# A graph attention kernel: k and v as float32 in the table and the picks, one float32 matmul a column in place of three bf16 ones

**Profiler page.** One profiled execution on the slowest core, in us unless ns is written; L12 is line 12 of the kernel. 1 busy time (PEld: TensorE's weight loads), 2 busy tenths in 40 slices (PEclk: granted clock), 3 DMA queues, 4 the chain that ended last, 5 costly groups with the idle time before them and its releaser, 6 DMA issues.

```text
span 1911.9 us, 60145 instructions
## 1 busy us (share of the span) xinstructions
PE 1557.1 (81%) x19628; PEld 1469.4 (77%) x19629; DVE 1510.0 (79%) x3658; ACT 1154.6 (60%) x2254; POOL 1056.3 (55%) x969
## 2 busy tenths in 40 slices
PE   2863887878878887887856999999999999999990
PEld 1742777777777777777756999999999999999990
DVE  2778777777777777777726888888888888888887
ACT  1451554544454444454436888888888888888871
POOL 4240777777777777777772444444444444444440
PEclk9665998989988899999888999999999999999995
DMA  9321888888888888888878777776777767777741
GB/s 351 110 89 57 311 313 309 313 297 316 302 304 313 307 310 310 298 308 307 312 277 283 223 220 223 225 224 218 225 220 223 226 216 225 223 220 224 221 145 50
DMA packets 202551, 470.78 MB, mean 246 GB/s; under 512 B 41920, under 2 KB 74944, under 8 KB 196058
## 3 DMA queue, kind: packets, MB, share of 16 engines
q1 hardware_dynamic: 149100, 291.36, 49.5%
q0 software_dynamic: 47040, 164.33, 22.0%
q10 hardware_dynamic: 6384, 14.75, 2.0%
HBM read 281.07 MB, written 202.00 MB: 253 GB/s over the span
## 4 chain that ended last, share of the span: by engine, by line
PE 50%; DMA 18%; issue 10%; DVE 10%; POOL 6%; ACT 3%; ACTq 2%; SPq 1%; DVEq 0%; POOLq 0%
DMA sorted_rows<-work 16%; PE meta L1135 12%; PE sum_bank L1135 11%; PE two_a L1153 6%; PE two_b L1153 6%; POOL sorted_rows L598 6%; PE one_c L1143 3%; PE one_d L1143 3%; PE two_a L1058 2%; PE two_b L1058 2%; ACTq L807 2%; ACT work L846 1%; DVE work L1408 1%; DMA work<-sorted_local 1%; PE one_d L1099 1%
## 5 line engine op out<-in xcount | busy, mean ns | idle before, releaser
L598 POOL DMA_INDIRECT sorted_rows<-work x588 | 637.5, 1084 | 208.1 <-issue 188.9
L655 POOL TENSOR_TENSOR work<-work 128x576 f32<-128x576 f32 x312 | 362.9, 1163 | 498.6 <-ACT work L888 498.6
L897 ACT ACTIVATE work<-work 128x768 f32<-128x768 bf16 x312 | 401.9, 1288 | 0.0
L1058 PE MATMUL two_a<-work 128*128 128x192 bf16 x2352 | 249.5, 261 | 117.8 <-DVE work L1369 115.7
L1058 PEld LDWEIGHTS two_a<-work 128*128 128x128 f16 x2352 | 201.7, 103 | 129.0 <-DVE work L1369 69.6
L1135 PE MATMUL meta<-work 128*128 128x100 f32 x1872 | 242.2, 279 | 43.2 <-issue 37.5
L1135 PEld LDWEIGHTS meta<-work 128*128 128x128 f32 x1872 | 220.7, 191 | 61.1 <-issue 61.1
L1058 PE MATMUL two_b<-work 128*128 128x192 bf16 x2352 | 248.8, 260 | 0.0
L1512 DVE TENSOR_REDUCE work<-work 128x24 f32<-128x576 f32 x312 | 235.0, 753 | 10.8
L1135 PE MATMUL sum_bank<-work 128*128 128x100 f32 x1872 | 241.5, 279 | 0.4 <-DVE acc L1486 0.2
L1135 PEld LDWEIGHTS sum_bank<-work 128*128 128x128 f32 x1872 | 220.9, 191 | 1.1 <-issue 1.0
(11 more groups left out here) (237 smaller groups left out, 2777.1 us busy)
## 6 DMA issues: line engine op xcount, KB each, us to landing
work<-sorted_rows SPq DMA_DIRECT2D x624, 294.0 KB, 3.0
work<-sorted_local SPq DMA_DIRECT2D x49, 1152.0 KB
work<-kv_table SPq DMA_DIRECT2D x196, 144.0 KB
sorted_rows<-pad_rows ACTq DMA_DIRECT2D x7, 2058.0 KB, 20.5
sorted_rows<-work POOLq DMA_INDIRECT x588
kv_table<-work SPq DMA_DIRECT2D x12, 576.0 KB, 3.4
work<-in_x SPq DMA_DIRECT2D x12, 192.0 KB, 3.7
out<-acc SPq DMA_DIRECT2D x4, 576.0 KB
```

Of the source, the lines that this page charges most:

```text
L598: pool.indirect_dma_start(out=rows_dram, out_offset=bass.IndirectOffsetOnAxis(ap=place_now[:, u, b:b + 1], axis=0), in_=payload[:, u, b * ...
L655: pool.tensor_tensor(now[:, :, 0:D].rearrange("p c (h f) -> p c h f", h=HEADS), blk[:, k, :, :, D:2 * D].rearrange("p m c (h f) -> p (m c) ...
L897: act.activation(hot_f[:, k % HOTF], hot[:, k % HOTS].rearrange("p n c -> p c n"), ACT.Copy).then_inc(hotf_made[k % PSEM], 1)
L1058: mm = pe.matmul(to, picked[:, u % 2, k * P:(k + 1) * P], window[:, u, :, n, :], start=(n == 0), stop=(n == 2))
```

**Timings so far.**

- time, median of 3 (lowest to highest): 1917.65 us (1916.2 to 1920.17)
- profiled execution: time, span: 1913.69 us, 1911.9 us
- PE, DVE, ACT, POOL busy share of the span: 81%, 79%, 60%, 55%
- 600 to 1000 us: PE, DVE, ACT, POOL busy: 320.19, 285.32, 195.69, 311.80 us of 400
- 600 to 1000 us: granted PE clock, DMA share: 0.91, 0.87
- 1100 to 1500 us: PE, DVE, ACT, POOL busy: 379.67, 354.77, 328.01, 172.04 us of 400
- 1100 to 1500 us: granted PE clock, DMA share: 1.00, 0.71

**Computes.**

```python
q = (embeds[rows] @ qW).reshape(e, HEADS, dh)
k = (embeds[cols] @ kW).reshape(e, HEADS, dh)
v = (embeds[cols] @ vW).reshape(e, HEADS, dh)
scores = jnp.clip(jnp.einsum('ehd,ehd->eh', q, k), -10.0, 10.0)
exp_s = jnp.exp(scores)
norms = jax.ops.segment_sum(exp_s, rows, num_segments=nvar)[rows]
w = exp_s / (norms + 1e-08)
res = jax.ops.segment_sum(w[:, :, None] * v, rows, num_segments=nvar).reshape(nvar, d)
return embeds + res          # then layernorm(x + this); rows = src, cols = dst
```

**Change tried.** k and v are no longer split: the table holds 192 float32 words a row in place of 576 bf16 values, the window is read as float32, the 0/1 matrix `picked` is float32 in place of fp16, and one float32 matmul a block stands for three bf16 ones. q is split in three as before, now straight into `q3`, without the copy that moved it there. The subtractions and copies of the split work on q alone. The path `slow` on GpSimd, which this input doesn't take, gathers float32 rows directly. Some buffers of the prologue lie elsewhere in SBUF.

```diff
-    kv3 = nc.dram_tensor("kv3_table", (NTAB, 3 * 2 * D), BF16).ap()
+    kv_dram = nc.dram_tensor("kv_table", (NTAB, 2 * D), F32).ap()
...
-        picked, at = share(at, [2, NCH * P], F16)
+        picked, at = share(at, [2, NCH * P], F32)
...
-        window, at = share(at, [QUAD, 2, 3, D], BF16)
+        window, at = share(at, [QUAD, 2 * D], F32)
...
             for t in range(TI):
                 pool.wait_ge(mid_made, t + 1)
-                pool.tensor_tensor(parts3[:, t % 2, :, :, 2], rest[:, t % 2], parts3[:, t % 2, :, :, 1], ALU.subtract
-                                   ).then_inc(low_made, 1)
+                of = slice(t * TSLOT, (t + 1) * TSLOT)
+                pool.tensor_tensor(q3[:, of, 2], rest[:, t % 2], q3[:, of, 1], ALU.subtract).then_inc(low_made, 1)
...
-                sp.wait_ge(low_made, t + 1)
-                sp.dma_start(kv3[t * TSLOT * P:(t + 1) * TSLOT * P, :].rearrange("(s p) w -> p s w", p=P),
-                             parts3[:, t % 2, :, 0:2].rearrange("p s x a d -> p s (x a d)")).then_inc(table_out[t % 2], 16)
+                sp.wait_ge(high_made, 4 * (t + 1))
+                sp.dma_start(kv_dram[t * TSLOT * P:(t + 1) * TSLOT * P, :].rearrange("(s p) w -> p s w", p=P),
+                             kv_f[:, t % 2]).then_inc(table_out[t % 2], 16)
...
-                sp.dma_start(window[:, u].rearrange("p x a b -> p (x a b)"), kv3[bass.ds(lo, P), :]
-                             ).then_inc(window_in[u], 16)
+                sp.dma_start(window[:, u], kv_dram[bass.ds(lo, P), :]).then_inc(window_in[u], 16)
...
                 for h in range(2):
+                    at = t * TSLOT + h * HALF
                     act.wait_ge(proj_made, 2 * t + h + 1)
-                    act.activation(parts3[:, t % 2, h * HALF:(h + 1) * HALF, :, 0], proj_ps[h], ACT.Copy
-                                   ).then_inc(high_made, 1)
+                    act.activation(kv_f[:, t % 2, h * HALF:(h + 1) * HALF].rearrange("p s (x d) -> p s x d", x=2),
+                                   proj_ps[h][:, :, 0:2], ACT.Copy).then_inc(high_made, 1)
+                    act.activation(q3[:, at:at + HALF, 0], proj_ps[h][:, :, 2], ACT.Copy).then_inc(high_made, 1)
...
-            def keep_q(t):
-                act.wait_ge(low_made, t + 1)
-                act.activation(q3[:, t * TSLOT:(t + 1) * TSLOT], parts3[:, t % 2, :, 2], ACT.Copy).then_inc(q_kept, 1)
...
                         to = kv_ps[part] if part == 2 else kv_ps[part][:, k % 4 // 2, k % 2]
-                        to = to.rearrange("p (x d) -> p x d", x=2)
-                        for n in range(3):
-                            mm = pe.matmul(to, picked[:, u % 2, k * P:(k + 1) * P], window[:, u, :, n, :],
-                                           start=(n == 0), stop=(n == 2))
+                        mm = pe.matmul(to, picked[:, u % 2, k * P:(k + 1) * P], window[:, u], start=True, stop=True)
...
                     if t < TI:
-                        at = slice(h * HALF, (h + 1) * HALF)
-                        ins = dve.tensor_tensor(rest[:, t % 2, at], proj_ps[h], parts3[:, t % 2, at, :, 0], ALU.subtract)
+                        at = t * TSLOT + h * HALF
+                        ins = dve.tensor_tensor(rest[:, t % 2, h * HALF:(h + 1) * HALF], proj_ps[h][:, :, 2],
+                                                q3[:, at:at + HALF, 0], ALU.subtract)
```

More of the change, by code:

```diff
@@ L185, in gnn_program @@
         payload, at = share(0, [QUAD, NCH, WROW], F32)
-        far_rows, at = share(at, [NCH, 2, 3, D], BF16)
         brow, at = share(at, [2, QUAD, NCH * P], F16)
@@ L195, in gnn_program @@
         dcol_i, EDGES_END = share(at, [NG, COLS], I32)
-        at = max(EDGES_END, MOVE_END)
+        rest, at = share(EDGES_END, [2, TSLOT, D], F32)
+        span, at = share(at, [2, 2], F32)
+        over_f, at = share(at, [1], F32)
+        diag, at = share(at, [ITERS, 2], F32)
+        flag_f, at = share(at, [1], F32)
+        high_row, at = share(at, [HI, HG * COLS], F16)
+        at = max(at, MOVE_END)
         in_row, n = share(at, [RB, P], BF16)
@@ L232, in gnn_program @@
         ch_h, at = share(at, [GH, HC], F16)
-        parts3, at = share(at, [2, TSLOT, 3, 3, D], BF16)
-        last3, at = share(at, [3, 3, D], BF16)
-        zeros_b, at = share(at, [3 * 2 * D], BF16)
+        kv_f, at = share(at, [2, TSLOT, 2 * D], F32)
+        last_kv, at = share(at, [2 * D], F32)
+        zeros_f, at = share(at, [2 * D], F32)
         weights, at = share(at, [3 * D], F32)
@@ L251, in gnn_program @@
         tail_col, at = share(at, [1], F32)
[L253 to L259, removed]
         src_lo, _ = share(2 * EIT, [NG, COLS], F16)
@@ L366, in gnn_program @@
         low_made = sem("low_made")
-        q_kept = sem("q_kept")
         table_out = sems("table_out", 2)
@@ L551, in _ @@
             pool.memset(one_row[:], 1.0).then_inc(consts, 1)
-            pool.memset(last3, 0.0).then_inc(consts, 1)
-            pool.memset(zeros_b, 0.0).then_inc(consts, 1)
+            pool.memset(last_kv, 0.0).then_inc(consts, 1)
+            pool.memset(zeros_f, 0.0).then_inc(consts, 1)
             pool.memset(q3[:, FULL_NT:NB], 0.0).then_inc(consts, 1)
@@ L562, in _ @@
                 pool.wait_ge(mid_made, t + 1)
-                pool.tensor_tensor(parts3[:, t % 2, :, :, 2], rest[:, t % 2], parts3[:, t % 2, :, :, 1], ALU.subtract
-                                   ).then_inc(low_made, 1)
+                of = slice(t * TSLOT, (t + 1) * TSLOT)
+                pool.tensor_tensor(q3[:, of, 2], rest[:, t % 2], q3[:, of, 1], ALU.subtract).then_inc(low_made, 1)
             pool.wait_ge(mid_made, TI + 1)
-            pool.tensor_tensor(last3[0:NREST, :, 2], rest[0:NREST, TI % 2, 0], last3[0:NREST, :, 1], ALU.subtract
+            pool.tensor_tensor(q3[0:NREST, FULL_NT, 2], rest[0:NREST, TI % 2, 0], q3[0:NREST, FULL_NT, 1], ALU.subtract
                                ).then_inc(low_made, 1)
@@ L607, in fast @@
                     scatter(u, at_c)
-            SLOW = 4
+            SLOW = 2
             def slow(c):
@@ L628, in slow @@
                         pool.indirect_dma_start(
-                            out=far_rows[:, k].rearrange("p x a b -> p (x a b)"), out_offset=None,
-                            in_=kv3, in_offset=bass.IndirectOffsetOnAxis(ap=dst_now[:, k:k + 1], axis=0),
+                            out=payload[:, u, k, 0:2 * D], out_offset=None,
+                            in_=kv_dram, in_offset=bass.IndirectOffsetOnAxis(ap=dst_now[:, k:k + 1], axis=0),
                             bounds_check=last_row, oob_is_err=False).then_inc(fetched, 16)
-                    to = payload[:, u, :, 0:2 * D].rearrange("p c (x d) -> p c x d", x=2)
                     pool.wait_ge(fetched, gathered)
[L634 to L638, removed]
                     scatter(u, at_c)
@@ L691, in _ @@
                                      ).then_inc(x_loaded[TI % XRING], 16)
-                sp.wait_ge(low_made, t + 1)
-                sp.dma_start(kv3[t * TSLOT * P:(t + 1) * TSLOT * P, :].rearrange("(s p) w -> p s w", p=P),
-                             parts3[:, t % 2, :, 0:2].rearrange("p s x a d -> p s (x a d)")).then_inc(table_out[t % 2], 16)
-            sp.wait_ge(low_made, TI + 1)
-            sp.dma_start(kv3[FULL_NT * P:NT * P, :], last3[:, 0:2].rearrange("p x a d -> p (x a d)")
-                         ).then_inc(rest_out, 16)
+                sp.wait_ge(high_made, 4 * (t + 1))
+                sp.dma_start(kv_dram[t * TSLOT * P:(t + 1) * TSLOT * P, :].rearrange("(s p) w -> p s w", p=P),
+                             kv_f[:, t % 2]).then_inc(table_out[t % 2], 16)
+            sp.wait_ge(high_made, 4 * TI + 2)
+            sp.dma_start(kv_dram[FULL_NT * P:NT * P, :], last_kv).then_inc(rest_out, 16)
             sp.wait_ge(consts, NCONST)
-            sp.dma_start(kv3[NT * P:NTAB, :], zeros_b).then_inc(rest_out, 16)
+            sp.dma_start(kv_dram[NT * P:NTAB, :], zeros_f).then_inc(rest_out, 16)
             regs = [sp.alloc_register(f"word{k}") for k in range(PER_J)]
@@ L788, in high @@
                     act.wait_ge(table_out[t % 2], 16 * (t // 2))
-                    act.wait_ge(q_kept, t - 1)
                 for h in range(2):
+                    at = t * TSLOT + h * HALF
                     act.wait_ge(proj_made, 2 * t + h + 1)
-                    act.activation(parts3[:, t % 2, h * HALF:(h + 1) * HALF, :, 0], proj_ps[h], ACT.Copy
-                                   ).then_inc(high_made, 1)
+                    act.activation(kv_f[:, t % 2, h * HALF:(h + 1) * HALF].rearrange("p s (x d) -> p s x d", x=2),
+                                   proj_ps[h][:, :, 0:2], ACT.Copy).then_inc(high_made, 1)
+                    act.activation(q3[:, at:at + HALF, 0], proj_ps[h][:, :, 2], ACT.Copy).then_inc(high_made, 1)
             def mid(t):
                 act.wait_ge(rest_made, 2 * t + 2)
```

(28 more changed lines are left out.)

**Effect.** New time over old: 1.0058, so slower.

The changed kernel takes 1930.79 us (median of 10 runs, 1927.73 to 1933.63); the kernel before, timed beside it, 1919.82 us (median of 10). The ratio is 1.0058, 95% interval 1.0047 to 1.0069: 11 us slower.

A forecast was written before the change was run, and what follows sets the result against it. GpSimd's scatter issue was taken to set the pace, with TensorE close behind; longer steps cost some 44 us and the prologue gives back about 8, for 1952 us, range 1908 to 2000.

The forecast's parts named there:

- GpSimd sets the pace, 16.6 us a step: Scatter phase, about 200 to 1030 us: GpSimd's scatter issue bounds it, 1.083 plus 0.305 us a scatter, twelve a step.
- The float32 matmuls add about 2.7 us a step, fill the slack of TensorE and some more: Scatter loop, TensorE: 0.07 us more for each of 36 columns, against waits of about 2.5 us a step.
- the way to the other side: Scatter loop: TensorE's waits absorb its extra work, the step stays 16.6 us, prologue's gain remains, 1908 us; faster 0.18.
- 1.083 us a scatter: Scatter phase, GpSimd: working time of each scatter between 300 and 1000 us, beside 0.305 us idle.
- The pick takes 0.8 us: Scatter loop, VectorE: writing float32 lengthens the pick from 541 ns to 0.8 us, another 1.0 us a step.
- Steps of 17.5 us, 44 us in all: Scatter loop: steps grow to about 17.5 us, 0.9 us more over 49 steps, some 44 us slower.
- The prologue gives back 8 us: Prologue chain: the three-part subtraction, 1.42 us some ten times, falls to a third of the size, saving about 8 us.
- Fewer window bytes don't matter: Scatter phase, DMA: window bytes fall by a third, but transfers are not what GpSimd waits for.

**Why the prediction was right in direction and wrong in size and cause.**

**The main cause.** VectorE makes a 0/1 matrix for every group of edges by a comparison, called the pick here. As float32 this pick makes VectorE hold up GpSimd's scatter instructions, and GpSimd's scatters set the pace. From the kernel before to the changed one the pick went from 0.54 to 0.84 us, the 588 scatters went from 637.5 to 664.2 us in sum, and the stretch from first to last scatter grew by the same 26.7 us; the shorter prologue gave 13.1 us back. Three runs isolate the pick. With float32 picks alone in the kernel before (TensorE still multiplying by three bf16 parts, the prologue as it was) the kernel took 1930.12 us (ratio 1.0065, interval 1.0042 to 1.0088), and its scatters 18.5 us more of the 26.7. With the picks alone put back to fp16 in the changed kernel (written where nobody reads them, TensorE using the matrices of the first step again) it took 1874.81 us, 2.2% faster than the kernel before, with scatters of 607.5 us in sum. With those fp16 picks written to nine rows of 130 in place of one run of 1152, which makes them 0.81 us long, it took 1871.04 us, with scatters of 607.1 us: in the changed kernel the length of the pick costs only in the mode in which the float32 pick accesses SBUF. Single scatters show it too. Of those that overlap a pick and neither of VectorE's two largest comparisons, 133 of 184 took over 1.02 us in the changed kernel, and 3 of 151 in that last run.

The Trainium skill, page "SBUF — State Buffer", section "Who interferes with whom", says that VectorE in one of its two-port modes, which a comparison with a scalar can enter, and GpSimd contend for one pair of ports, and that the one which comes second is blocked until the first is done. The traces agree that scatters are held to the end of a pick: one ended 0.12 us after the float32 pick beside it, 1.24 us long in place of 0.97. They differ on who comes second: that pick had begun 0.30 us after the scatter and still delayed it, and so it was with 91 of the 133 held scatters.

**The direction** was right, and by luck: 1952 us forecast, 1930.79 measured, slower by 11 us and not by 34. TensorE's extra work, on which the forecast rested, did not set the pace, and what made the kernel slower, scatters that themselves run longer, was not in the forecast.

**"GpSimd sets the pace, 16.6 us a step"** (a step of the scatter loop has twelve scatters), with TensorE and VectorE following, was right: GpSimd's idle time a scatter is 0.305 us before and after. The step comes to 16.7 us by the prediction's own terms.

**"The float32 matmuls add about 2.7 us a step, fill the slack of TensorE and some more"** is the step that failed. The matmul's duration was well estimated (0.334 us measured for 0.32), and TensorE's busy time did grow by 2.7 us a step, but this work is not what made the kernel slower. With a fourth bf16 matmul for each block of 128 columns in the kernel before, which kept TensorE busy 369 us of 400 in place of 320, the time was 1917.94 us beside 1917.86 (ratio 0.9999, interval 0.9985 to 1.0013); and with the float32 matmuls in place and the picks put back to fp16, a step took 16.1 us. TensorE's waits were GpSimd's pace handed back through the buffers; in the changed kernel they fell from 102.8 to 42.0 us between 300 and 1000 us. The prediction had named just this as the way to the other side, and it would have led to 1908 us, because it too took GpSimd's 1.083 us a scatter as fixed.

**"1.083 us a scatter"** is the other half of the failure: it was read as the duration of the instruction and held fixed, and it became 1.133 us. It is a mean: the median was 976 ns, and 68.3 us of the 637.5 lay above 0.968 us each, of which 61.6 us in scatters that overlap a pick or one of VectorE's two largest comparisons. That term could grow with VectorE's instructions, and did.

**"The pick takes 0.8 us"** was right (0.836 us), but it was entered as work on VectorE. Its cost fell on another engine.

**"Steps of 17.5 us, 44 us in all"** came out as 17.2 us (842.8 us over 587 scatters, times twelve) for 16.7, so 26.7 us in the traces. The 0.9 us a step is not the sum of the terms named: matmuls of 2.7 us over a slack of 2.5 leave 0.2. And 44 us less 8 on top of the 1917.65 us of the kernel before make 1953.7, not 1952; the 1908 is 1.7 us low in the same way.

**"The prologue gives back 8 us"** was mis-sized: 13.1 us. The forecast took the subtraction that splits the projections, 1.42 us, to stand some ten times in the chain of waits; up to the first scatter that chain has it six times, and two single ones of 0.77 us, 10.1 us in all. In the changed kernel the pair takes 0.62 us:

```profile
116.03 0.62 DVE work L1162 x2
```

So the subtraction can't have given all of the 13.1 us. The copy that moved q's parts (1.06 us in one link of the chain before) is gone too, and ScalarE's copy of the second part took 1158 ns before and takes 515 ns; how much each of these gave was not isolated.

**"Fewer window bytes don't matter"** (the table rows loaded for each group of edges) was not tested alone, and nothing contradicts it: DMA traffic fell from 306 to 287 GB/s between 600 and 1000 us, and the scatters' pace did not gain.

What stays open: the float32 picks alone explain 18.5 of the 26.7 us by which the stretch from first to last scatter grew. The changed kernel's scatters take 664.2 us where the float32 picks alone make 656.0, and a fourth matmul on top of those picks made 657.0, so a fuller TensorE is not shown to be the reason. Open is also why in the changed kernel with short picks the scatters are held up for 38.3 us only, where in the kernel before it is 68.3. The hold-ups beside VectorE's largest comparison, of 2048 fp16 elements twice a step, fell from 40.4 to 16.6 us, so the scatters meet it at other moments; which part of the change moves them was not isolated.

**What to carry to other kernels.**

Where GpSimd's indirect transfers set the pace, look at the spread of their durations and not at the mean. In the kernel before, 61.6 of the 68.3 us above the shortest lay in scatters that overlap a comparison of VectorE, and this part grew with VectorE's picks although no semaphore ties the two while they run. Before pricing more work on a second engine, ask whether its waits are the pace of the first one handed back: here 49 us more work in 400 went in for nothing. And ask who else is held while a wider data type is written: here VectorE wrote the float32 picks, TensorE read them in time it had to spare, and GpSimd paid.

**What the runs showed of the hardware that was not expected.**

The mode of a VectorE comparison can be chosen by the layout alone. An fp16 compare of 1152 elements took 0.52 us (median) from one run to one run and 0.81 us from one run of 1152 to nine rows of 130 of which 128 are written. Of the scatters that overlap the slower one and neither of VectorE's two largest comparisons, 0 of 184 were held in the kernel before. In the changed kernel 3 of 151 were, and each of these also overlapped a smaller comparison of 384 elements. The Trainium skill, page "VectorE: DVE Perf Modes", section "What auto-detection actually checks", says that the two-port mode is taken where the outermost counts of source and destination are both even or equal; 1152, as the contiguous source counts when it is taken as one run, and 9 are neither, and the trace agrees: the pick got slower and held nothing. Whether that makes a better kernel depends on the rest: in the kernel before, these picks cost 0.33%, since GpSimd then stood idle 17.7 us more and its scatters were only 6.2 us shorter.

Which of the two began first shows in where a held scatter ends. In the changed kernel 91 held scatters had begun before the pick, and each ended about 0.12 us after it; 42 had begun while the pick ran, and each ended about 0.84 us after it. With the float32 picks alone it was 58 and 74, at the same two distances.

A comparison of two tensors in SBUF held up scatters too: a scatter that began 0.29 us after such a comparison of 1600 fp16 elements ended 0.84 us after the comparison's end, 1.52 us long in place of 0.97.

TensorE's granted clock changed with what stood between its matmuls. Between 600 and 1000 us its mean was 0.91 of the higher of its two levels (2.4 GHz) in the kernel before, and 0.97 with the fourth matmul, where the waits for picks had shrunk from 102.8 to 34.0 us (300 to 1000 us). TensorE's busy time grew by 2.0 us a step, where 36 matmuls of 0.083 us make 3.0. So a part of the extra work seems to have been paid by the clock; no run isolates it.
